# Two-branch attention into a mixture of experts on one core: head norms on GpSimd per half group, extra score maxima on TensorE, and a new order at the hand-over

**Profile.** The page is one execution under the profiler, slowest core; times in us unless marked ns, Lnnn a source line. Parts: engine busy times, 40 slices in busy tenths (PEclk is TensorE's granted clock), DMA queues, the critical chain, the costliest instruction groups (busy, mean ns, idle before and its releaser), DMA issues.

```text
span 1168.9 us, 21285 instructions
## 1 busy us (share of the span) xinstructions
PE 1058.2 (91%) x8016; PEld 530.6 (45%) x8016; DVE 967.8 (83%) x1169; ACT 910.5 (78%) x1485; POOL 399.9 (34%) x563
## 2 busy tenths in 40 slices
PE   6379999999999999999998998999889998999998
PEld 3012222222222222222222235767677776777876
DVE  7799999999999999999998724788866987688665
ACT  5169999999999999898998875866756775677665
POOL 3352323223232323232314332364423532352333
PEclk9569999999999999999997867998989898989999
DMA  8901110111011101110010005655557565756773
GB/s 276 290 3 47 48 47 9 41 48 48 12 38 49 47 20 30 49 47 24 27 49 20 3 1 126 171 145 140 135 144 193 132 154 137 190 140 165 187 194 100
DMA packets 80470, 108.89 MB, mean 93 GB/s; under 512 B 23536, under 2 KB 33520, under 8 KB 80368
## 3 DMA queue, kind: packets, MB, share of 16 engines
q1 hardware_dynamic: 70752, 103.07, 33.2%
q10 hardware_dynamic: 9616, 4.46, 1.5%
HBM read 95.57 MB, written 11.93 MB: 92 GB/s over the span
## 4 chain that ended last, share of the span: by engine, by line
PE 41%; DVE 32%; ACT 14%; DMA 5%; issue 4%; POOL 2%; SPq 1%; ACTq 0%; DVEq 0%; POOLq 0%
DVE NEGMAX L1046 22%; PE PS L1300 12%; ACT PR L843 9%; PE PS L1273 6%; PE PS L1403 5%; PE PS L1405 5%; PE PS L1404 5%; DMA GATE<-gate_d 3%; DVE HF L1070 3%; DVE XC L992 2%; PE PS L1246 2%; PE PS L1282 2%; DVE HL L1078 2%; ACT HH L935 1%; ACT PS L942 1%
## 5 line engine op out<-in xcount | busy, mean ns | idle before, releaser
L1046 DVE TENSOR_REDUCE NEGMAX<-PS 128x1 f32<-128x1024 f32 x512 | 586.0, 1216 | 38.3 <-PE PS L1246 37.0
L843 ACT ACTIVATE PR<-PS 128x512 f32<-128x512 f32 x1024 | 544.1, 599 | 73.4 <-PE PS L1273 62.6
L1300 PE MATMUL PS<-PR,VG 128*32 128x256 f32 (+1 forms) x3840 | 337.5, 425 | 9.8 <-ACT PR L843 0.6
L1273 PE MATMUL PS<-QB,KB 32*128 32x512 bf16 x1024 | 286.8, 397 | 2.8 <-ACT PR L843 2.0
L1070 DVE TENSOR_TENSOR HF<-PS,GATE 128x1024 f32<-128x1024 f32 x128 | 156.0, 1222 | 105.0 <-ACT PS L942 72.0
L1246 PE MATMUL PS<-KA,QA 32*128 32x512 bf16 x1024 | 194.7, 401 | 48.6 <-DVE NEGMAX L1046 39.8
L942 ACT ACTIVATE PS<-PS 128x1024 f32<-128x1024 f32 x128 | 129.2, 1010 | 95.4 <-PE PS L1405 94.2
L676 POOL TENSOR_TENSOR ORC<-OSB,MINUS 128x16 f32<-128x16 f32 x32 | 93.7, 2929 | 274.9 <-ACT OSB L863 260.5
L1273 PEld LDWEIGHTS PS<-QB,KB 32*128 32x128 bf16 x1024 | 80.6, 92 | 227.0 <-ACT PR L843 155.7
L753 POOL TENSOR_TENSOR HL<-HF,HH 128x1024 fp32r<-128x1024 f32 (+1 forms) x46 | 104.8, 2280 | 178.5 <-ACT HH L935 178.2
L935 ACT ACTIVATE HH<-HF 128x1024 fp32r<-128x1024 f32 (+1 forms) x136 | 139.7, 1028 | 25.8 <-DVE HF L1070 24.8
(11 more groups left out here) (178 smaller groups left out, 855.9 us busy)
## 6 DMA issues: line engine op xcount, KB each, us to landing
GATE<-gate_d SPq DMA_DIRECT2D x256, 256.0 KB, 4.1
QA<-q_stack SPq DMA_DIRECT2D x64, 128.0 KB, 2.6
QB<-q_stack SPq DMA_DIRECT2D x16, 256.0 KB, 2.9
KB<-k_stack SPq DMA_DIRECT2D x16, 256.0 KB, 2.9
KA<-k_stack SPq DMA_DIRECT2D x60, 64.0 KB, 2.4
q_stack<-PARTS SPq DMA_DIRECT2D x12, 256.0 KB, 4.5
k_stack<-PARTS SPq DMA_DIRECT2D x12, 256.0 KB, 4.4
RAWU<-in_L_ffn_W_up_dram ACTq DMA_DIRECT2D x4, 512.0 KB, 11.1
```

Of the source, the lines that this page charges most:

```text
L843: nc.scalar.activation(PR[:, s % PRING, r, :], PS[:, SCORE_BANK[n], :], ACT.Exp, scale=SCALE_A).then_inc(p_ready, 1)
L1046: nc.vector.tensor_reduce(NEGMAX[:, hs % 2, col:col + 1], PS[:, e:e + 2, :].rearrange("p b n -> p (b n)"), axis=AX_X, op=ALU.max, negate=T ...
L1273: mm(PS[:, SCORE_BANK[n], :], KB[strip, u, mt * P:(mt + 1) * P], QB[strip, u, half * BANK:(half + 1) * BANK], start=True, stop=True).then_ ...
L1300: last = mm(PS[STRIP * r:STRIP * (r + 1), 7, cols], VG[:, u, mt, r // 2, :], PR[:, s % PRING, r, cols], start=mt == 0, stop=mt == TB - 1 a ...
```

**Timings so far.**

| | before |
|---|---|
| time, median of 3 runs | 1163.82 us (1159.25 to 1165.16) |
| time of the profiled execution | 1170.74 us |
| its span | 1168.9 us |
| TensorE busy | 1058.2 us (91%) |
| VectorE busy | 967.8 us (83%) |
| ScalarE busy | 910.5 us (78%) |
| GpSimd busy | 399.9 us (34%) |
| mean granted clock of TensorE | 0.904 |

**Task.**

```python
def attn_a(x, ...):                       # x: 2 x 1024 x 128, normalised first
    # 16 heads, each with two query/key pairs of size 4 and one value of size 8
    lam = exp(sum(lambda_q1 * lambda_k1)) - exp(sum(lambda_q2 * lambda_k2)) + LAMBDA_INIT
    sdpa = lambda qi, ki: softmax(einsum('bnhd,bmhd->bhnm', qi, ki) * scale) @ v
    o = sdpa(q[..., 0, :], k[..., 0, :]) - lam * sdpa(q[..., 1, :], k[..., 1, :])
    o = o * rsqrt(mean(square(o), -1) + 1e-5) * sub_norm_w * (1 - LAMBDA_INIT)   # over the 8 of a head
    return o.reshape(B, N, C) @ w_proj.T + b_proj

def ffn(x, ...):                          # 64 experts, width 64, the best 8 by affinity, plus a shared one
    aff = x @ centroids.T
    idx = top_k(aff + biases, 8);  w = sigmoid(aff[idx]);  w = w / (sum(w) + 1e-8)
    return silu(x @ Ws_up) @ Ws_down + sum_e cw[:, e] * (silu(x @ W_up[e]) @ W_down[e])

x = x + attn_a(layernorm(x));  x = x + ffn(layernorm(x))
x = x + attn_b(layernorm(x));  x = x + ffn(layernorm(x))
```

**Change tried.**

- The norm over the heads moves to GpSimd alone, eleven small operations per half group right behind its output; ScalarE's squares and roots and VectorE's sums and reciprocals go. Multiplying by the norm's weights stays one GpSimd operation per batch.
- GpSimd splits the maxima ahead of the division of the outputs, no longer behind it.
- The two operations that form minus lambda move from VectorE to GpSimd.
- TensorE forms the pairs 6 to 25 of the maxima's scores twice. Once the maxima have ended it forms one more pair in every step, which nobody reads.
- The first affinities get their sigmoid from ScalarE's exponential and two VectorE operations.
- At the hand-over the first two steps of the experts are interleaved with the last outputs: TensorE's up(0) goes ahead of the last values and up(1) ahead of the last output tile, ScalarE's silus likewise; VectorE no longer waits for all outputs. Side stages stand one step earlier. In the experts' first 6 steps VectorE makes all low parts.

The buffers for weights that are read early move too, to room that is free at that time. Core of the diff:

```diff
@@ -50,6 +50,7 @@
 BODY = 2 * QPG
 HEAD_Q = 4
 PRING = 4
+HEAD_TWICE = 6
 SCORE_ORDER = (1, 3, 0, 2)
 
 
@@ -143,13 +144,12 @@
 
 SIDE = {
 
-    NQ - 28: [("rms_squares", 0), ("rms_sums", 0)], NQ - 26: [("rms_root", 0)], NQ - 25: [("rms_scale", 0)],
-    NQ - 11: [("heads_T", 0)], NQ - 10: [("proj", 0), ("stats", ("f", 0))], NQ - 9: [("norm", ("f", 0))],
-    NQ - 8: [("x_T", ("f", 0))], NQ - 7: [("affinity", 0)], NQ - 6: [("top", 0)], NQ - 5: [("sum", 0)], NQ - 3: [("gate_T", 0)],
+    NQ - 12: [("heads_T", 0)], NQ - 11: [("proj", 0), ("stats", ("f", 0))], NQ - 10: [("norm", ("f", 0))],
+    NQ - 8: [("x_T", ("f", 0))], NQ - 7: [("affinity", 0)], NQ - 6: [("top", 0)], NQ - 5: [("sum", 0)], NQ - 4: [("gate_T", 0)],
 
     (0, 1): [("heads_T", 1)], (0, 3): [("proj", 1), ("stats", ("f", 1))], (0, 5): [("norm", ("f", 1))],
     (0, 7): [("x_T", ("f", 1))], (0, 8): [("affinity", 1)], (0, 10): [("top", 1)], (0, 12): [("sum", 1)],
-    (0, 14): [("gate_T", 1), ("rms_squares", 1), ("rms_sums", 1)], (0, 15): [("rms_root", 1), ("rms_scale", 1)],
+    (0, 14): [("gate_T", 1), ("heads", 1)],
     (1, 2): [("heads_T", 2)], (1, 4): [("proj", 2), ("stats", ("f", 2))], (1, 5): [("y_T", 0), ("stats", ("b", 0))],
     (1, 6): [("norm", ("f", 2))], (1, 7): [("norm", ("b", 0))], (1, 8): [("x_T", ("f", 2))], (1, 9): [("affinity", 2)],
     (1, 10): [("heads_T", 3), ("x_T", ("b", 0))], (1, 11): [("top", 2)], (1, 12): [("proj", 3), ("stats", ("f", 3))],
@@ -212,8 +212,9 @@
     return g % WIDES < FULL
 
 
-DVE_SIDE = ("proj", "stats", "norm", "y_T", "out_b", "top", "sum", "rms_sums")
-POOL_SIDE = ("stats", "x_T", "affinity", "top", "sum", "rms_scale")
+DVE_SIDE = ("proj", "stats", "norm", "y_T", "out_b", "top", "sum")
+POOL_SIDE = ("stats", "x_T", "affinity", "top", "sum", "heads")
+POOL_BUSY = 6
 
 
 def works(where, stages):
...
@@ -224,7 +225,7 @@
 def low_on_pool(g):
 
     n, w = divmod(g + 1, WIDES)
-    return works((n, w), DVE_SIDE) and not works((n, w), POOL_SIDE) or not works((n, w), POOL_SIDE) and w % 3 == 0
+    return g >= POOL_BUSY and (works((n, w), DVE_SIDE) and not works((n, w), POOL_SIDE) or not works((n, w), POOL_SIDE) and w % 3 == 0)
 
 
 def lows_before(g, pool):
...
@@ -662,6 +658,9 @@
             for n, (dst, src, hi) in enumerate(((WSUL, RAWSU, WSUH), (WSDL, RAWSD, WSDH))):
                 low_weights(n + 2, dst, src, hi)
 
+            pool.wait_ge(lam_exp, 1)
+            link(nc.gpsimd.tensor_tensor(neg_lam[:], lam_e[:, 1:2], lam_e[:, 0:1], op=ALU.subtract))
+            link(nc.gpsimd.tensor_scalar(neg_lam[:], neg_lam[:], -LAMBDA_INIT, None, ALU.add))
             pool.wait_ge(ld_mix, 16 * 9)
             pool.wait_ge(ln_xn, NCH)
             nc.gpsimd.tensor_tensor(X[:], X[:], BPROJ[:].unsqueeze(1).to_broadcast([P, NT, DIM]), op=ALU.add).then_inc(xb_ok, 1)
@@ -669,8 +668,6 @@
             def output(k):
 
                 pool.wait_ge(p_ready, TILE["out", k] + 1)
-                if k == 0:
-                    pool.wait_ge(lam_ok, 1)
                 sums, each = OSB[:, k % 2, :, VD], ORC[:].rearrange("p (m s) -> p m s", s=2)
                 base = 5 * k
                 nc.gpsimd.tensor_tensor(ORC[:], sums, MINUS[:].to_broadcast([P, 4 * R]), op=ALU.pow).then_inc(o_step, 1)
...
@@ -689,33 +686,48 @@
                 nc.gpsimd.tensor_tensor(O[:, k // 2, 4 * (k % 2):4 * (k % 2) + 4, :].rearrange("p t (h v) -> p (t h) v", v=VD),
                                         tm[:, :, 0, :], tm[:, :, 1, :], op=ALU.add).then_inc(o_done, 1)
 
-            for hs in range(1, 2 * NG - 2):
+            def heads_norm(k):
+
+                o = O[:, k // 2, 4 * (k % 2):4 * (k % 2) + 4, :].rearrange("p t (h v) -> p (t h) v", v=VD)
+                pool.wait_ge(o_done, k + 1)
+                link(nc.gpsimd.tensor_tensor(rms_q[:], o, o, op=ALU.mult))
+                link(nc.gpsimd.tensor_tensor(rms_q[:, :, 0:4], rms_q[:, :, 0:4], rms_q[:, :, 4:8], op=ALU.add))
+                link(nc.gpsimd.tensor_tensor(rms_q[:, :, 0:2], rms_q[:, :, 0:2], rms_q[:, :, 2:4], op=ALU.add))
+                link(nc.gpsimd.tensor_tensor(rms_v[:], rms_q[:, :, 0], rms_q[:, :, 1], op=ALU.add))
+                link(nc.gpsimd.tensor_scalar(rms_v[:], rms_v[:], 1.0 / VD, EPS_A, ALU.mult, ALU.add))
+                link(nc.gpsimd.tensor_tensor(rms_r[:], rms_v[:], POWER[:].to_broadcast([P, 8]), op=ALU.pow))
+                link(nc.gpsimd.tensor_tensor(rms_t[:], rms_r[:], rms_r[:], op=ALU.mult))
+                link(nc.gpsimd.tensor_tensor(rms_t[:], rms_t[:], rms_v[:], op=ALU.mult))
+                link(nc.gpsimd.tensor_scalar(rms_t[:], rms_t[:], -0.5, 1.5, ALU.mult, ALU.add))
+                link(nc.gpsimd.tensor_tensor(rms_r[:], rms_r[:], rms_t[:], op=ALU.mult))
+                link(nc.gpsimd.tensor_tensor(o, o, rms_r[:].unsqueeze(2).to_broadcast([P, 8, VD]), op=ALU.mult))
+
+            def heads(b):
+
+                pool.wait_ge(v_cp, NG)
+                nc.gpsimd.tensor_tensor(
+                    XC[:, b * TB:(b + 1) * TB, :].rearrange("p t (g v) -> p t g v", v=2 * VD),
+                    O[:, b * GPB:(b + 1) * GPB, :, :].rearrange("p g t v -> p t g v"),
+                    SUBW[:].rearrange("p j v -> p (j v)").unsqueeze(1).unsqueeze(1).to_broadcast([P, TB, GPB, 2 * VD]),
+                    op=ALU.mult).then_inc(heads_ok, 1)
+
+            for hs in range(1, 2 * NG):
+                shift_parts(hs)
                 if hs >= 2:
                     output(hs - 2)
-                shift_parts(hs)
-                if hs % 2 == 0:
+                if hs % 2 == 0 and hs < 2 * NG - 2:
                     pool.wait_ge(av_done, TB * hs)
                     values((hs // 2 + 1) % 2, hs // 2 + 1)
+                if 2 <= hs < 2 * NG - 1:
+                    heads_norm(hs - 2)
+                if hs == 2 * NG - 3:
+                    heads(0)
 
             def side(where):
 
                 for stage, arg in SIDE.get(where, ()):
-                    if stage == "rms_scale":
-
-                        heads = O[:, arg * GPB:(arg + 1) * GPB, :, :]
-                        flat = heads.rearrange("p g t (h v) -> p (g t h) v", v=VD)
-                        pool.wait_ge(rms_r_ok, arg + 1)
-                        newton(rms_r[:], rms_t, rms_s, rms_step)
-                        pool.wait_ge(v_cp, NG)
-                        pool.wait_ge(rms_step, 2 * arg + 1)
-                        nc.gpsimd.tensor_tensor(flat, flat, rms_r[:].unsqueeze(2).to_broadcast([P, TB * GPB * 2, VD]),
-                                                op=ALU.mult).then_inc(rms_step, 1)
-                        pool.wait_ge(rms_step, 2 * arg + 2)
-                        nc.gpsimd.tensor_tensor(
-                            XC[:, arg * TB:(arg + 1) * TB, :].rearrange("p t (g v) -> p t g v", v=2 * VD),
-                            heads.rearrange("p g t v -> p t g v"),
-                            SUBW[:].rearrange("p j v -> p (j v)").unsqueeze(1).unsqueeze(1).to_broadcast([P, TB, GPB, 2 * VD]),
-                            op=ALU.mult).then_inc(heads_ok, 1)
+                    if stage == "heads":
+                        heads(arg)
                     elif stage == "x_T" and arg[0] == "f":
 
                         cols = slice(chunk_of(arg) * BANK, (chunk_of(arg) + 1) * BANK)
@@ -754,14 +766,12 @@
                                         op=ALU.subtract).then_inc(hl_pool, 1)
 
             for where in range(NQ - BODY + HEAD_Q, NQ):
-                if where in (NQ - 22, NQ - 14):
-                    hs = 2 * NG - 2 + (where == NQ - 14)
-                    output(hs - 2)
-                    shift_parts(hs)
                 side(where)
-                if where == NQ - 4:
-                    output(2 * NG - 2)
-            output(2 * NG - 1)
+                if where == NQ - 11:
+                    heads_norm(2 * NG - 3)
+            for k in (2 * NG - 2, 2 * NG - 1):
+                output(k)
+                heads_norm(k)
             for g in range(2 * NCH * WIDES):
                 n, w = divmod(g, WIDES)
                 side((n, w))
...
@@ -900,7 +900,10 @@
                     elif stage == "affinity":
                         side_evac(item, AFF, PS[:, bank, 0:4 * E].rearrange("p (t e) -> p t e", e=E))
                         act.wait_ge(*evacuated(item))
-                        nc.scalar.activation(EX, AFF, ACT.Sigmoid).then_inc(ex_ok, 1)
+                        if isinstance(where, int):
+                            nc.scalar.activation(EX, AFF, ACT.Exp, scale=-1.0).then_inc(ex_ok, 1)
+                        else:
+                            nc.scalar.activation(EX, AFF, ACT.Sigmoid).then_inc(ex_ok, 1)
                     elif stage == "gate_T":
                         if arg >= 2:
                             act.wait_ge(gate_w, 16 * (arg - 1))
...
@@ -951,12 +947,20 @@
                 act.wait_ge(down_ok, (n + 1) * WIDES)
                 nc.scalar.activation(YS[:], PS[:, DOWN_BANK, :], ACT.Copy).then_inc(y_evac, 1)
 
```

(77 more changed lines are left out.)

**Effect.** The edit saved 2.4% of the run time.

| | before | after |
|---|---|---|
| time, median | 1164.49 us (4 runs, 1159.25 to 1166.16) | 1136.04 us (4 runs, 1133.80 to 1136.93) |
| span of the profiled execution | 1168.9 us | 1135.1 us |
| VectorE, ScalarE, GpSimd busy | 83%, 78%, 34% | 85%, 79%, 45% |
| mean granted clock of TensorE | 0.904 | 0.974 |

The ratio of the times is 0.9757, with a 95% interval of 0.9727 to 0.9788: 28.5 us faster, where 28 us were forecast. The 0.904 belongs to one execution, which ran with 0.95 as its high clock; in 20 other executions of the kernel before, on two other chips, the mean granted clock was 0.950 to 0.963. So most of the step from 0.904 to 0.974 is not the change's.

A forecast was written before the change was run, and what follows sets the result against it. Bounds: VectorE's maxima at the head and in the attention, TensorE at low clock in the attention's last steps, and the serial hand-over to the experts. Six gains sum to 28 us, giving 1136 us, range 1126 to 1148.

The forecast's parts named there:

- Minus lambda: At the head, moving this operation to GpSimd frees VectorE's unbroken maxima of a 5.25 us hold; 5.2 us gain.
- Early pairs formed twice: Ahead of the first scores, forming these pairs twice may lift TensorE's clock; 1.2 us gain.
- The batch's norm over the heads: In the attention, its work between VectorE's maxima and the dip of TensorE's clock to 0.50 both go; 5.5 us gain.
- Redundant pairs hold the clock in the last steps: After the maxima, extra pairs keep TensorE at full clock for the attention's last 8 steps; 5 us gain.
- The hand-over: From last values to VectorE's first gating, the wait for all outputs goes and some 2.5 us remain; 7 us gain.
- Splitting maxima first, and the second batch's norm off the experts: A wait before the last half group goes, and the norm leaves the experts' ScalarE and VectorE; 4 us gain.
- The way to a slower end: GpSimd delivers shift rows late in 31 half groups, 1.2 us lost each, 1173 us; slower had chance 0.02.

**Why the time was as predicted although four of the sum's six terms were not.**

The kernel got 28.5 us faster mainly because three serial pieces left the attention. Put back into the changed kernel one at a time, the norm over the heads once per batch cost 8.2 us (1144.24 against 1136.04), the serial hand-over to the experts 6.6 us (1142.65), and the forming of minus lambda on VectorE 4.7 us (1140.70). That is 19.5 of the 28.5 us. Most of the rest lies in the last twelve steps of the attention, where TensorE's clock no longer stays at half; no single cause of that was isolated. The forecast of 28 us came out through errors that cancel; that it lies within 0.5 us of the measured gain is luck. In what follows a half group is eight steps of the attention, VectorE's copy of the rows of shifts marks each of the 32 half groups, and figures of single stretches are from one profiled execution each. Term by term:

1. **Minus lambda, 5.2 us forecast.** Right in place and nearly in size. Back on VectorE it costs 4.7 us in time and 3.9 us in the trace of the head. Between the kernel before and the changed kernel with its early pairs formed once, the head became 5.9 us shorter. The traces point at why an operation on one element per partition took 5.25 us: it reads two SBUF tensors, it began while GpSimd's 128x4096 subtraction was running (8.81 us), and both before and with it put back it ended with that subtraction, within 0.1 us. On GpSimd, behind the subtraction, it takes 0.20 us. No run took GpSimd's subtraction away, so the cause is argued from where the two end. The Trainium skill, GPSIMD Engine Reference, section Specifications, says that GpSimd's SBUF interfaces are shared with VectorE, with contention for VectorE instructions that have two SBUF inputs. The trace agrees: maxima from PSUM ran on beside the same subtraction at 1.2 us each.

2. **Early pairs formed twice, 1.2 us gain forecast.** These are the score matmuls for VectorE's maxima ahead of the first step, which were to lift the clock early. Wrong in sign. With the pairs formed once, the way from the first maximum to the second copy of the shifts is 41.38 us instead of 43.28, a cost of 1.9 us, by one trace. The step that failed: "may lift the clock before the first scores". TensorE was busy 8.0 to 8.5 of every 10 us between 40 and 70 us, in place of 4.3 to 5.3, and the clock stayed at 0.50 throughout. It rose only after the first scores and values had begun, in both, near 73.5 us and near 69.7 us. What the extra matmuls did was to delay the maxima at half clock.

3. **The batch's norm over the heads, 5.5 us forecast.** The mechanism was right, the size too small. The two half groups that hold it took 45.50 us before and 38.28 after, 7.2 us, and put back it cost 8.2 us, 6.3 us of it in these two half groups. VectorE's own share is 2.4 us (1.22, 0.24, 0.94). ScalarE's is 1.06 us of squares, 0.31 us of roots and two table loads of 1.28 us. What was under-counted is what follows: with ScalarE away TensorE waits, its clock falls to 0.50 from 628 to 641 us in the kernel before, and VectorE waits for pair after pair, up to 1.44 us at a time. The Trainium skill, ScalarE: Activation LUTs, section What ACT_TABLE_LOAD costs, gives about 1283 ns for a load; the trace has 1.28 us.

4. **Redundant pairs hold the clock in the last steps, 5 us forecast.** These are two score matmuls in each of the last ten steps that nobody reads. The stretch gained more than that, but mostly not by this step. From the last copy of the shifts to the end of the last values the kernel took 40.67 us before and 30.93 after, 9.7 us. The pairs account for 2 to 3 us: taken out of the changed kernel they cost 2.7 us, an amount that the intervals do not separate from zero; added alone to the old kernel they gained 2.1 us (ratio 0.9976, 0.9960 to 0.9992). The 2.7 us mixes two outcomes: without the pairs two of four executions took 1136.68 and 1135.85 us, like the changed kernel, with the same mean clock, 0.974, and two took 1141.24 and 1140.73 us, with 0.968. So where the clock falls it costs about 5 us, and the changed kernel without the pairs often does not lose it. Nor do the pairs always hold the clock. In windows of 1 us, from the last copy to the first gating, the low clock lasted, in the one trace of each kernel:

| kernel | low clock, us |
|---|---|
| before | 31.4 |
| before with the pairs | 17.1 |
| after without the pairs | 13.7 |
| after with the serial hand-over | 6.8 |
| after with the batch norm, lambda, sigmoid or split put back, each | 3.4 |
| after; after with the early pairs once | 0.0 |

With the pairs it still fell in the traces of six kernels of eight, and rose sooner. The difference between 31.4 and 13.7 us comes with the other changes; which of them makes it is not shown. Before, TensorE waited 1.17 us for GpSimd's late split of the last maxima and 1.77 us for the layer norm's result, both just ahead of a fall of the clock, and ScalarE loaded tables twice. With the first sigmoid made by ScalarE again, which brings two table loads back, the stretch grew by 1.7 us and the median by 2.5 us, both within the spread. What the earlier side stages are worth alone was not tried. The size of a step was off as well: at the full clock a step takes 2.13 us and not 2.4, against 3.10 us at half clock, so each step that no longer runs at half clock gains 1.0 us, not 0.7.

5. **The hand-over, 7 us forecast.** Right in mechanism and size. The forecast counted from 706.9 us, where the last values start and do not yet end; that way the distance to the first gating was 9.8 us and is 1.3 us, where 2.5 us were expected to remain. From their end it was 7.9 us before and is 0.3 us after; with the serial order put back it is 7.65 us in the trace, and the time grows by 6.6 us. The serial order has a second cost that the forecast did not name: TensorE is idle for over 4 us, and the clock then falls in the experts' first steps, in all three traces with that order (at 0.50 for about 6.8, 3.4 and 3.4 us) and in none of the seven others.

6. **Splitting maxima first, and the second batch's norm off the experts, 4 us forecast.** Over-counted. The last half group became 0.7 us shorter. Putting the batch norm back, the second batch's share in the experts included, made the stretch from the first gating to the end no longer: 448.6 us against 449.8. So that work was hidden there.

**The way to a slower end** named GpSimd's extra norm delivering the shift rows late in each half group, and held it unlikely because the split now comes first. That was right for that reason: with the split put behind the division again and the norm left on GpSimd, most half groups grew from 19.14 to about 19.45 us and the time by 9.6 us, which would have taken a third of the gain. This loss does not add to the others; it exists only with the norm on GpSimd.

Open: the stretch from the first gating to the end is 2.4 us shorter in the profile of after, and between 447.9 and 450.4 us in all variants of it, against 452.1 us in the kernel before and in that kernel with the redundant pairs added. No run isolates why; the fall of the clock behind the serial hand-over is not enough, as the changed kernel with that order has the fall and the 447.9 us.

**What to carry to other kernels.**

When an engine sits in an unbroken run of work, look for tiny operations in it that last microseconds: one with two SBUF inputs beside a long GpSimd operation was worth moving here (4.7 us). Work that is done once per batch in the middle of a pipeline costs its own time plus the clock it makes TensorE lose; in small pieces on an engine with room, GpSimd at 34% busy before, it left the half groups at 19.14 us, provided that what others wait for goes first in that engine's queue (9.6 us otherwise). Filler matmuls are to be measured alone, and in several executions: at the end they were worth 2 to 3 us on average, at the head they cost 1.9 us. And when a forecast's sum comes out right, its terms may still not have: here four of six missed.

**What the runs showed of the hardware.**

- With the early pairs formed twice TensorE was busy 8.0 to 8.5 of every 10 us from 40 to 70 us, nearly all by pairs of 32-row matmuls, and the granted clock was 0.50 (1.2 GHz) all that time. It was 1.00 (2.4 GHz) once scores and values ran beside the pairs: from 74 us, and from 70 us where the pairs were formed once.
- The same TensorE wait of 1.7 us for the gates was followed by a fall of the clock in the kernel without the pairs and by none in the kernel after, and with the pairs by a fall in most variants. Without the pairs two of four executions had a mean clock of 0.968 and two 0.974. A single profile does not show whether a kernel's clock holds.
- With the serial hand-over TensorE was idle for 4.4 to 4.5 us, and the clock, high before, fell within that wait or right behind it and was 0.50 for 3.4 to 6.8 us; in the seven traces without that order it stayed at 1.00 there.
- One execution of the kernel before had 0.95 as its high clock from end to end; its VectorE-bound half groups were 19.21 instead of 19.14 us.
